# A 4096-wide attention and feed-forward sandwich on 8 cores: order of the scalings in the convolution, ten weight slots and bf16 write-backs in the first down pass, conversions spaced

**Profiler page.** One profiled execution on the slowest core, in us unless ns is written; L12 is line 12 of the kernel. 1 busy time (PEld: TensorE's weight loads), 2 busy tenths in 40 slices (PEclk: granted clock), 3 DMA queues, 4 the chain that ended last, 5 costly groups with the idle time before them and its releaser, 6 DMA issues.

```text
span 3218.7 us, 55844 instructions; the slowest of 8 cores (3183.9 to 3218.7 us)
## 1 busy us (share of the span) xinstructions
PE 2984.1 (93%) x21030; PEld 2015.0 (63%) x21030; DVE 2032.1 (63%) x3202; ACT 1084.2 (34%) x1763; POOL 418.2 (13%) x792
## 2 busy tenths in 40 slices
PE   3899999999988999999999999999999999999993
PEld 3788778754334444444444444468888878888881
DVE  7677777745355642255455444476677798888777
ACT  4666666645444000022222222201121122222313
POOL 0111111110100111111111111111111111111110
PEclk8899999999998999999999999999999999999995
DMA  7788878899985779888888989869999987899984
GB/s 229 132 142 144 144 132 143 139 139 124 168 258 171 125 131 147 143 138 147 140 138 148 146 146 155 147 221 192 194 208 200 219 283 198 233 224 235 220 263 194
DMA packets 157684, 563.50 MB, mean 175 GB/s; under 512 B 18945, under 2 KB 45345, under 8 KB 149538
## 3 DMA queue, kind: packets, MB, share of 16 engines
q0 software_dynamic: 102144, 420.63, 69.7%
q1 hardware_dynamic: 47210, 127.01, 12.4%
q10 hardware_dynamic: 8064, 12.28, 2.0%
HBM read 792.72 MB, written 125.85 MB: 285 GB/s over the span
## 4 chain that ended last, share of the span: by engine, by line
PE 68%; DMA 13%; DVE 11%; issue 5%; ACT 2%; SPq 0%; DVEq 0%; ACTq 0%; POOLq 0%
PE ps L782 29%; PE ps L1021 22%; PE ps L883 7%; DMA pool<-xpad 3%; DMA pool<-downbf 3%; DMA pool<-downw 2%; PE ps L992 2%; PE ps L714 2%; PE ps L948 2%; ACT pool L1099 1%; DMA x2sp<-pool 1%; DMA moesp<-pool 1%; DVE pool L1412 1%; PE ps L771 1%; DVE pool L1404 1%
## 5 line engine op out<-in xcount | busy, mean ns | idle before, releaser
L1021 PE MATMUL ps<-pool 128*128 128x256 bf16 x8960 | 994.8, 274 | 42.8 <-DVE pool L1716 42.7
L1021 PEld LDWEIGHTS ps<-pool 128*128 128x128 bf16 x8960 | 878.9, 98 | 158.8 <-issue 51.7
L782 PE MATMUL ps<-pool 128*128 128x512 bf16 x4368 | 943.7, 379 | 1.2 <-DVE pool L1590 0.8
L782 PEld LDWEIGHTS ps<-pool 128*128 128x128 bf16 x4368 | 427.2, 98 | 516.6 <-issue 2.4
L883 PE MATMUL ps<-pool 128*128 128x256 bf16 x4608 | 527.9, 279 | 42.0 <-DVE pool L1414 41.1
L883 PEld LDWEIGHTS ps<-pool 128*128 128x128 bf16 x4608 | 459.8, 100 | 110.0 <-issue 47.7
L1713 DVE TENSOR_TENSOR pool<-pool 128x1024 bf16<-128x1024 bf16 x320 | 220.5, 689 | 206.8 <-PE ps L1021 90.2
L1224 ACT ACTIVATE pool<-ps 128x512 f32<-128x512 f32 x156 | 93.0, 597 | 539.7 <-PE ps L782 353.6
L1716 DVE TENSOR_TENSOR pool<-pool 128x1024 bf16<-128x1024 bf16 x320 | 219.0, 684 | 0.0
L662 POOL DMA_DIRECT2D pool<-downbf x248 | 131.2, 529 | 666.7 <-PE ps L1021 627.3
L1273 ACT ACTIVATE pool<-ps 128x512 f32<-128x512 f32 x112 | 56.6, 619 | 345.4 <-PE ps L1021 345.4
(11 more groups left out here) (234 smaller groups left out, 2979.5 us busy)
## 6 DMA issues: line engine op xcount, KB each, us to landing
pool<-downbf POOLq DMA_DIRECT2D x248, 512.0 KB, 8.4
pool<-wconv POOLq DMA_DIRECT2D x144, 512.0 KB, 9.4
downbf<-downw POOLq DMA_DIRECT2D x130, 512.0 KB, 13.4
pool<-upw POOLq DMA_DIRECT2D x128, 512.0 KB, 10.9
pool<-downw POOLq DMA_DIRECT2D x72, 512.0 KB, 10.5
pool<-xpad SPq DMA_DIRECT2D x16, 2048.0 KB, 9.6
pool<-fc1w POOLq DMA_DIRECT2D x32, 512.0 KB, 8.8
x2sp<-pool SPq DMA_DIRECT2D x8, 2048.0 KB, 13.9
```

Of the source, the lines that this page charges most:

```text
L782: it = te.matmul(pbf[pair_bank(j, i)], w[:, k * 128 : (k + 1) * 128], x[:, k * 512 : (k + 1) * 512], start=(k == 0), stop=(k == 15))
L1021: it = te.matmul(pbf[down_bank(f, i)][:, p * 256 : (p + 1) * 256], dfm7[:, 2 * gr + a, fi, p * 128 : (p + 1) * 128], b[:, a, bi], start=(g ...
```

**Starting point.**

| what | before |
|---|---|
| median of the timed runs | 3221.05 us |
| the profiled execution's own time | 3219.76 us |
| its span on the slowest core | 3218.7 us |
| TensorE matmuls busy | 2984.1 us (93%), mean granted clock 0.966 |
| VectorE / ScalarE / GpSimd busy | 2032.1 / 1084.2 / 418.2 us |
| DMA: bytes, mean rate | 563.50 MB, 175 GB/s |
| convolution matmuls (L883) | 4608, busy 527.9 us |
| down matmuls (L1021) | 8960, busy 994.8 us |
| whole span: VectorE idle ahead of a form (L1403) for ScalarE's A·tap1 (L1099) | 130.1 us over 48 operations |
| longest DMA pieces on the chain of waits between 815 and 910 us (projection) | 41.8 us for an input load of 2048 KB, 41.4 us for a store of 2048 KB |
| the same input load, median of all 16 | 9.6 us |
| second down pass: a 512 KB store of SBUF to HBM, median to landing | 8.8 us |
| a 512 KB weight granule, median to landing | 8.4 us from bf16, 10.5 us from fp32 |
| HBM to HBM conversion, median to landing | 13.4 us |

**Task.**

```python
x = x + LN(attn(LN(x)))     # x: 2 x 4096 x 4096; LN without scale in the sandwich
x = x + LN(ffn(LN(x)))

attn: y = conv1d(x, conv_w, width 3, 4096 -> 3*1024); q, k, v = split(y)
      q, k, v by 1024 -> 16 heads x 64; causal softmax inside blocks of 128
      o @ wo (1024 -> 1024) @ proj_w (1024 -> 4096)
ffn:  h = relu(x @ up_w)**2              # 4096 -> 8192
      shared = h @ down_w                # 8192 -> 4096
      routed = ((x @ fc1_w) @ expert_w * sum(top2(x @ gate_w))) @ fc2_w   # via 2048
      LN(shared + routed) * gamma + beta
```

**Patch.**

1. Convolution: ScalarE scales tap 1 by A in place directly after A²·tap2, without waiting for VectorE's forms of the phase before. B·tap1 is then made of the scaled tap, by B/A. VectorE's second form waits for the second scaling of the phase instead of the third. The ring slot of tap 1 is given back after the sixth form instead of the third.
2. Down, first pass: ten slots instead of six; the four more lie in buffers of the up stage, so their first loads wait for its end and its stores. The second pass has six.
3. The 42 granules that come as fp32 in the first pass are written by SyncE from their slot, as bf16, to HBM; VectorE's in-place difference waits for that write. The 12 conversions inside the first pass fall away, and the second pass reads all 160 granules as bf16.
4. Conversions: 18 instead of 16 ahead of the projection weights, and instead of 10 in one go before the projection, one after each of its eight row tiles.
5. In the first pass the forms of the activations are built two granules later; the coefficients of the first pass's norm are computed over four granules of the second instead of in one, the final terms begin two granules later, and two loads of the tail's residual rows come later.

```diff
-F_SLOTS = (200448, 204544, 208640, 212736, 216832, 196352)
+F_SLOTS = (200448, 204544, 208640, 212736, 216832, 196352, 167680, 171776, 175872, 182016)
 N_RING = 6
+N_DEEP = 10
...
-FSTEP = [n for n in range(9 * NGR + 3, 16 * NGR) if n % 4 != 3][0:96]
+FSTEP = [n for n in range(9 * NGR + 5, 16 * NGR) if n % 4 != 3][0:96]
...
+KEPT = tuple((f, gr) for f in range(1, 7) for gr in range(NGR) if (f, gr) not in CVT_PRE)
+CVT = CVT_PRE + KEPT
...
 def slot_of(g):
 
-    return g % N_RING
+    n = g - E_DOWN
+    if n >= 8 * NGR:
+        return (E_DOWN + n - 8 * NGR) % N_RING
+    i = n % N_DEEP if n >= 0 else 0
+    return i if i >= N_RING else (E_DOWN + i if n >= 0 else g) % N_RING
...
-    ws = [sem[f"ws{s}"] for s in range(N_RING)]
+    ws = [sem[f"ws{s}"] for s in range(N_RING)] + cw[0 : N_DEEP - N_RING]
+    ws_base = [0] * N_RING + [3 * NPH // N_CONVSL] * (N_DEEP - N_RING)
+    kp = [sem[f"kp{i}"] for i in range(3)]
...
-        eng.wait_ge(ws[slot_of(g)], 16 * LOADS[g])
+        eng.wait_ge(ws[slot_of(g)], 16 * (ws_base[slot_of(g)] + LOADS[g]))
...
+        for i, (f, gr) in enumerate(KEPT):
+            g = E_DOWN + f * NGR + gr
+            if i >= 3:
+                sy.wait_ge(kp[i % 3], 16 * (i // 3))
+            loaded(sy, g)
+            sy.dma_start(dcvt[CVT.index((f, gr))], wslot[slot_of(g)]).then_inc(kp[i % 3], 16)
...
-                po.wait_ge(sem["cwv"], NF * q + (4, 3, 4)[j])
+                po.wait_ge(sem["cwv"], NF * q + (4, 6, 4)[j])
...
-        convert(16)
+        convert(18)
...
-        convert(10)
...
-                po.wait_ge(sem["pj"], 64)
+                for t in range(NT):
+                    po.wait_ge(sem["pj"], 8 * t + 8)
+                    convert(1)
...
-            slot_free(po, PREV[g])
             f, gr = (g - E_DOWN) // NGR, (g - E_DOWN) % NGR
+            if PREV[g] is None:
+                po.wait_ge(sem["dq"], 8 * GALL)
+                po.wait_ge(sem["eu"], 4 * GU)
+                po.wait_ge(sem["hc"], 16 * GU)
+                po.wait_ge(sem["hd"], 16 * GU)
+            else:
+                slot_free(po, PREV[g])
             if f == FB and gr == 0:
-                po.wait_ge(sem["cvt"], 16 * len(CVT))
+                for i in range(3):
+                    po.wait_ge(kp[i], 16 * len(KEPT[i::3]))
             ready = CVT_PRE if f < FB else CVT
             src = dcvt[CVT.index((f % FB, gr))] if (f % FB, gr) in ready else ddown[f % FB, gr]
             po.dma_start(wslot[slot_of(g)], src).then_inc(ws[slot_of(g)], 16)
-            if 1 <= f < 7 and gr in (5, 15):
-                convert(1)
...
             conv_loaded(se, p, 1)
+            se.activation(g1, g1, AF.Identity, scale=PT_A).then_inc(sem["csc"], 1)
+            se.wait_ge(sem["csc"], 4 * (p - 1) + 2)
             se.wait_ge(sem["cwv"], NF * p)
-            se.activation(ck1, g1, AF.Identity, scale=PT_B).then_inc(sem["csc"], 1)
-            se.activation(g1, g1, AF.Identity, scale=PT_A).then_inc(sem["csc"], 1)
+            se.activation(ck1, g1, AF.Identity, scale=PT_B / PT_A).then_inc(sem["csc"], 1)
...
-                ve.wait_ge(sem["csc"], 4 * (p - 1) + 3)
+                ve.wait_ge(sem["csc"], 4 * (p - 1) + 2)
...
+            if divmod(n, NGR) in KEPT:
+                i = KEPT.index(divmod(n, NGR))
+                ve.wait_ge(kp[i % 3], 16 * (i // 3 + 1))
             ve.tensor_tensor(raw[:, :, 0:4:3], raw[:, :, 0:4:3], raw[:, :, 1:3], ALU.subtract).then_inc(sem["bs"], 1)
...
-            if f == 0 and 4 <= gr < 16:
-                q = 4 + gr
+            if f == 0 and 6 <= gr < 18:
+                q = 2 + gr
...
-            if n == 9 * NGR:
-                coefs(0)
+            if 9 * NGR <= n < 9 * NGR + 4:
+                (coefs_a, coefs_b, coefs_c, coefs_d)[n - 9 * NGR](0)
```

More of the change, by code:

```diff
@@ L128 @@
 CVT_PRE = tuple((f, gr) for f in range(FB) for gr in range(NGR) if f in (0, 7) or gr % 5 in (0, 1, 3) or gr == 2)
-CVT = CVT_PRE + tuple((f, gr) for f in range(1, 7) for gr in (7, 17))
+KEPT = tuple((f, gr) for f in range(1, 7) for gr in range(NGR) if (f, gr) not in CVT_PRE)
+CVT = CVT_PRE + KEPT
 FC1_HEAD = ((0, 0), (1, 0), (0, 1), (1, 1))
@@ L189 @@
     "sc", "mx8", "ex", "tr", "pt", "rl", "om", "nm", "ot", "oe",
[1 row of a table removed]
[1 row of a table added]
     "pj", "pea", "pev", "lx0", "lx1", "sq1", "mv1", "r1", "x2r", "sq2", "mv2", "r2", "t2r",
     "tg", "tga", "tgv", "sp0", "sp1",
-    "gwl", "ggm", "gtop", "gdg", "gbm", "gbv",
[1 row of a table removed]
+    "gwl", "ggm", "gdg", "gbm", "gbv",
[1 row of a table added]
     "ws0", "ws1", "ws2", "ws3", "ws4", "ws5", "sm", "sw", "scp", "dq", "eu", "hc", "hd",
[1 row of a table removed]
[1 row of a table added]
     "bs", "br", "bg", "md", "fr", "cpy", "cmb", "du", "ds", "da", "pd", "gbs", "us",
@@ L550, in sp_program @@
         sy.dma_start(x2f[0], dx2sp[4]).then_inc(x2l[0], 16)
-        granule_done(sy, 15 * NGR + 13)
-        sy.dma_start(x2f[1], dx2sp[5]).then_inc(x2l[1], 16)
         sy.wait_ge(sem["us"], 16 * 15)
@@ L556, in sp_program @@
             sy.dma_start(gb4[2 * w : 2 * w + 2], dgb[w : w + 1].broadcast_to([2, D])).then_inc(sem["gb4"], 16)
-        granule_done(sy, 15 * NGR + 15)
+        granule_done(sy, 15 * NGR + 17)
+        sy.dma_start(x2f[1], dx2sp[5]).then_inc(x2l[1], 16)
+        granule_done(sy, 15 * NGR + 18)
         sy.dma_start(x2f[2], dx2sp[6]).then_inc(x2l[2], 16)
-        granule_done(sy, 15 * NGR + 17)
+        granule_done(sy, 15 * NGR + 19)
         sy.dma_start(x2f[3], dx2sp[7]).then_inc(x2l[3], 16)
@@ L1817, in final_term, with coefs_a @@
                                         ALU.mult, ALU.add).then_inc(sem["fq"], 1)
-        def coefs(ps):
+        def coefs_a(ps):
             ve.wait_ge(sem["da"], 32 * (ps + 1))
@@ L1828, in coefs, with coefs_b @@
             ve.scalar_tensor_tensor(cf[1], s2, 1.0 / D, cf[8], ALU.mult, ALU.subtract).then_inc(sem["cva"], 1)
+        def coefs_b(ps):
+            s1, s2, u1, u2, ug, ub = (csum[:, i] for i in range(6))
             step(ve.tensor_scalar(cf[9], cf[0], gm, None, ALU.mult))
@@ L1836, in coefs, with coefs_c @@
             step(ve.scalar_tensor_tensor(cf[11], ub, 1.0 / D, cf[11], ALU.mult, ALU.subtract))
+        def coefs_c(ps):
             ve.wait_ge(sem["cra"], ps + 1)
@@ L1845, in coefs, with coefs_d @@
             ve.tensor_tensor(cf[3], cf[10], cf[11], ALU.subtract).then_inc(sem["cvb"], 1)
+        def coefs_d(ps):
             ve.wait_ge(sem["crb"], ps + 1)
@@ L1888, in dve_program @@
             post(15, i)
-        coefs(1)
+        coefs_a(1)
+        coefs_b(1)
+        coefs_c(1)
+        coefs_d(1)
         step(ve.tensor_copy(ccol[:, :, 0:1], cf[6].unsqueeze(2)))
```

**After the run.** New time over old: 0.9772, so faster.

The changed kernel takes 3153.93 us (median of 4 executions) where the kernel before, timed beside it, takes 3224.86 us. The ratio is 0.9772, with a 95% interval of 0.9744 to 0.98; 2.28% of the 3221.05 us stated for before are 73 us. Single executions of either kernel in which one die ran at a lower clock stay in the medians, but not in the ratios. The profiled execution took 3154.09 us, its slowest core 3152.4 us.

What follows compares the result with a forecast made beforehand. The prediction took a loop of VectorE and ScalarE to hold TensorE in the convolution. Its terms, 42 + 8 + 15 - 3 = 62 us off 3221, gave 3159 us, 8 times in 10 between 3115 and 3198 us.

Steps and rivals of the forecast that it cites:

- 42 in the convolution: Convolution: taking A·tap1 off the loop of VectorE and ScalarE gains 42 us of a possible 63.
- 8 in the projection: Projection, TensorE idle 26 us: spacing the ten conversions issued together, which long transfers meet, should give 8 us.
- 15 in the second down pass: Second down pass, TensorE idle 30 us: VectorE's 30.6 us of waits for fp32 granules, now bf16; 15 us gained.
- 3 lost in the first: First down pass: 42 stores replace 12 conversions and VectorE must see each land; a loss of 3 us.
- the 63 that it had worked out: Convolution: 24 pairs of phases at 21.12 us would need 507 us, 63 us less than the stretch.
- some waits will turn into waits for taps: Convolution: DMA share rising from 0.82 to about 0.9 makes some waits tap waits; 42 us of the 63 taken.
- The bound by the fastest recurring pair of phases: Convolution: 24 pairs at the 21.12 us that one pair's 192 matmuls took would need 507 us.
- the 41 us of idle time: Convolution: of VectorE's 133 us idle only TensorE's idle time counts, 570.00 less 528.87, 41 us.
- The two transfers of 41 us: Projection: the long transfers on the chain meet ten conversions issued together; spacing these should give 8 us.
- 10.5 + 8.8 us: First down pass: load and store together, about 19 us, fit only narrowly into seven granules of lead, about 23 us.
- The other side of the prediction: First down pass: stores fill the DMA queues, VectorE stalls 3 us at 42 granules, 126 us, ending at 3282 us; slower 0.06.

Runs made afterwards that it cites:

- the down part alone: The changed kernel with the convolution and the spacing of conversions as in the kernel before; 3206.15 us, ratio 0.9975.

**Why the prediction was right, and where its terms were not.**

The prediction was 3159 us, 62 us off: 42 in the convolution, 8 in the projection, 15 in the second down pass, and 3 lost in the first. Measured were 3153.93 us and a ratio of 0.9772, which is 73 us. The sum came near, but by terms that were off in both directions, and that they partly cancelled is luck.

**Main cause: the loop between ScalarE and VectorE in the convolution, shown.** Before, ScalarE waited for the last form of a phase, made B·tap1 (1.9 us), then A·tap1 (1.9 us), and only then could VectorE make its second form. One turn of this loop in the timeline of the kernel before (L1415 is the last form, L1098 B·tap1, L1099 A·tap1, L1403 the second form):

```profile
406.14 1.22 DVE L1415 TENSOR_TENSOR pool<-pool 128x2048 bf16<-128x2048 bf16 x1
...
407.45 1.91 ACT L1098 ACTIVATE pool<-pool 128x2048 bf16<-128x2048 bf16 x1 [6.68 <-DVE pool L1415]
409.27 1.89 ACT L1099 ACTIVATE pool<-pool 128x2048 bf16<-128x2048 bf16 x1
411.26 1.23 DVE L1403 TENSOR_TENSOR pool<-pool 128x2048 bf16<-128x2048 bf16 x1 [2.77 <-ACT pool L1099]
```

VectorE stood 2.77 us in each phase, two phases took 23.85 us, and TensorE, with 21.1 us of work for them, waited. The change puts A·tap1 ahead of the wait. With this part alone in the kernel before, the time fell from 3214.4 to 3157.54 us on one chip, 57 us. With the wait put back ahead of A·tap1 in the changed kernel, but A·tap1 still the first of the two, two phases took 21.86 us and the convolution 522 us instead of 568 before and 505 after: most of the gain (46 of 63 us) is that one scaling of 1.9 us left the loop, the rest that the wait did. With VectorE then made to wait for both scalings, the same operations in the same order took 577 us, and the time was 3208.41 us beside 3214.74 for before: the convolution's gain was gone.

**The size of this term was wrong.** The prediction took 42 us of the 63 that it had worked out, since the DMA share would rise and "some waits will turn into waits for taps". The convolution gave 63.2 us in the mean of the cores. The DMA share did rise, from 0.82 to 0.98, and ScalarE's waits for taps rose from 16.2 to 62.6 us; but freed of the loop, VectorE ended the last form of each phase 3 to 10 us before TensorE ended that phase, and none of it reached TensorE, which stood 0.3 us in the whole stage. A wait that moved to an engine with slack cost nothing here. The bound by the fastest recurring pair of phases (24 times 21.12 us = 507 us) was the right estimate: 505 us.

**Idle time and clock: not two terms that add up.** On the slowest cores (569.0 to 504.8 us) 41 us were TensorE's idle time, and 23 were its clock, for its busy time fell from 527.9 to 504.8 us for the same 4608 matmuls. But the clock was no cause of the 569 us. The slowest core of the kernel before, in windows with the length, TensorE's busy time, PEclk, DMA share and GB/s:

```profile
406.37:417.00 10.63, 10.63 (x98) 1.00 0.84 151
...
427.50:430.22 2.72, 0.00 (x0) 1.00 0.00 0
430.22:435.00 4.78, 4.78 (x29) 0.64 0.93 153
435.00:441.00 6.00, 6.00 (x57) 1.00 0.84 129
```

After 2.72 us without a matmul the granted clock is 0.64 over the next 4.78 us, that is, the 1.2 GHz level (0.5) for most of it, and 29 matmuls take the time of 45; then it is back at 1.00, the 2.4 GHz level. The pair of phases takes 1.7 us more of TensorE, 22.79 instead of 21.12 us. Core 0 of the same execution stood just as long ahead of each pair, and its clock stayed at 1.00:

```profile
405.68 21.12 PE L883 MATMUL ps<-pool 128*128 128x256 bf16 x192 [2.74 <-DVE pool L1414]
429.53 21.12 PE L883 MATMUL ps<-pool 128*128 128x256 bf16 x192 [2.73 <-DVE pool L1414]
```

Both cores need 23.85 us for a pair of phases. Where the clock fell, the next pause was only 1.07 us. Over the whole convolution core 0 was idle 58 us with 509 us of matmuls, core 5 was idle 41 us with 528 us, and they took 567 and 569 us: the loop of ScalarE and VectorE set the time, and what the clock took was idle time otherwise. So neither the 41 us of idle time, of which the prediction said that only they count, nor the clock measures what the loop cost. The 63 us do, as the loop's period of 23.85 us against TensorE's 21.12 us gives them (24 times 2.73 us is 66 us). The Trainium skill, "TensorE: Matmul & The Clock Gate", section "Part 1: The HAM clock gate", describes a state after idling, at 1.2 GHz; the trace of core 5 agrees, and on core 0 pauses of the same length were not followed by it.

**The projection: mis-sized.** 8 us were expected of spacing ten conversions. The projection lasted 163.0 us instead of 165.4 in the mean, 2.4 us less. In four other executions on one chip it lasted 164.5 and 166.2 us with the ten conversions in one go, 161.1 and 160.7 us with them spaced, some 4.5 us less. The two transfers of 41 us are gone from the chain of waits of the changed kernel between 776 and 880 us, as forecast, but they were worth only 2 to 5 us to TensorE; no kernel was run with the spacing alone. Attention, which the prediction left out, lost 2.9 us: it lost 2.1 us with the convolution part alone as well (162.0 to 164.1 us) and nothing with the down part alone (162.0 us), so this goes with the shorter convolution, behind which TensorE waits for the k weights (2.3 us with the convolution part alone).

**The first down pass: right mechanism, mis-sized.** The prediction took 10.5 + 8.8 us for the load of an fp32 granule and its store, against 23 us of lead, and lost 3 us. The pass lost 12.6 us in the mean of the cores of the two profiled executions. On one chip, where the pass took 498.4 us with six slots and no stores, it took 505.0 us in two kernels with the stores, so 6 to 13 us are the range. The chain of waits of the kernel after, one of several such places (start, duration):

```profile
2261.34 18.27 DMA pool<-downw
...
2279.68 10.35 DMA downbf<-pool
...
2290.12 0.70 DVE pool L1740
```

Load and store take 28.6 us, more than the lead of 23 us, and TensorE waits. The durations of the kernel before didn't hold, because the stores themselves load the DMA engines: the median fp32 load rose from 9.9 us in this pass to 15.4 us. With the stores and their wait taken out and the ten slots kept, it was 8.0 us, and the pass took 500.8 us, instead of 505.0 with the stores on the same chip and 511.4 in the changed kernel's profile. Ten slots without the stores brought nothing over six: 500.8 against 498.4 us on that chip. The other side of the prediction, a stall of 3 us at each stored granule, came in part for VectorE (79.3 us in 32 waits, 2.5 us each), but VectorE had slack for most of it, and TensorE stood 23 us in this pass, before 13 us.

**The second down pass: right, slightly small.** 15 us were expected, 18.7 came (524.3 to 505.6 us). The reason given, bf16 instead of fp32 granules, carries only part: with the 30 fp32 granules put back the pass still took 513.8 us. Where the other 10 us come from stays open: the coefficients, the final terms and the loads for the tail were moved together.

**The tail: not in the prediction.** The change moves three of the four loads of the tail's residual rows, not two, to later granules, and the tail lost 7 us in the mean. In every kernel with the moved loads it is 74 to 76 us long, in the one with the convolution part alone 68.6 us, as before. The queue of SyncE before and after (start, duration, transfer), and in a fence of its own behind each the transfer on the chain that follows the last matmul:

```profile
3122.51 0.32 SPq L552 DMA_DIRECT2D pool<-x2sp  x1
...
3135.64 0.34 SPq L558 DMA_DIRECT2D pool<-x2sp  x1
3138.61 0.35 SPq L560 DMA_DIRECT2D pool<-x2sp  x1
```

```profile
3152.31 6.74 DMA pool<-gbbf
```

```profile
3069.63 0.34 SPq L570 DMA_DIRECT2D pool<-x2sp  x1
3078.62 0.34 SPq L572 DMA_DIRECT2D pool<-x2sp  x1
3081.70 0.32 SPq L574 DMA_DIRECT2D pool<-x2sp  x1
```

```profile
3082.18 10.51 DMA pool<-gbbf
```

Before, the three loads of 2048 KB were issued 30, 17 and 14 us ahead of the small gamma and beta transfer that the last block waits for; after, 12.6, 3.6 and 0.5 us ahead, and it takes 10.51 instead of 6.74 us. In the mean of the eight cores it takes 15.6 instead of 8.4 us, 7.2 us more, which is the tail's whole loss; on core 0 it takes 20.1 instead of 6.5 us, and the tail 80.4 instead of 66.7 us. With the convolution part alone it takes 7.9 us, and 13.7 to 14.9 us in the four other kernels with the moved loads. That the loads delay it is read from this and not tested alone, as those kernels have the other moves of the second pass too.

So 21 us too little in the convolution, with 4 in the second down pass, stood against 6 too much in the projection, 3 in attention, 10 in the first down pass and 7 in the tail; in the mean of the cores of the two profiled executions the kernel became 61 us shorter, and 62 us had been forecast. The timed runs say 73 us, of which the convolution part alone gave 57. The other parts are thus worth about 16 us there and 2 us in the two profiled executions. The prediction had 20 us for them. The larger figure has more behind it: on one chip the whole change with the wait put back was 14 us longer in the convolution than the convolution part alone, and as long over its whole span (3143.6 and 3143.2 us in the mean of the cores), so its other parts were worth 14 us there too.

**What to carry to other kernels.**

In a loop of two engines, count what stands between one engine's signal and the next one's start. An operation that needs nothing from the signal belongs ahead of it, and if it must stay behind, it should at least not stand before the operation that is waited for: swapping two scalings alone gave 46 of 63 us here. Size such a gain by the loop's period against the fastest stretch that the trace already shows, not by the idle time of one core, and discount it for a rising DMA load only where the engine that would wait for the data has no slack.

Where an in-place operation must wait for a store, take the latencies of loads and stores from a trace in which the stores run, not from one without them.

**What the runs showed of the hardware.**

- A DMA share of 0.98 over 505 us of convolution went with 0.3 us of idle time on TensorE (slowest core of the kernel after).
- A pause of 2.7 us of TensorE was followed by the 1.2 GHz level on core 5 (1.7 us more for the next 192 matmuls) and by an unchanged 2.4 GHz level on core 0, in the same execution. Both cores took the same 23.85 us for a pair of phases. The granted clock was also below 1.00 without idle time: 0.97 on two cores of the kernel with the convolution part alone, where 4608 matmuls took 516 us and not 505.
- A load of 2048 KB issued 0.5 us ahead of a small transfer, and two more within 15 us ahead of it, went with 15.6 us for that transfer, in the mean of eight cores. Where the last of the three was issued 7 to 15 us ahead, it took 8.4 us.
- 42 stores of 512 KB, 22.0 MB of the 128.15 MB that the DMA engines moved in the first pass, went with nearly double the median latency of the loads around them (8.0 to 15.4 us fp32, 7.3 to 13.3 us bf16), on the slowest cores of the two executions.
